# New order tables for the five engines of a batch loop, and separate places for nine late products

**Profile.** The page is one execution under the profiler, slowest core; times in us unless marked ns, Lnnn a source line. Parts: engine busy times, 40 slices in busy tenths (PEclk is TensorE's granted clock), DMA queues, the critical chain, the costliest instruction groups (busy, mean ns, idle before and its releaser), DMA issues.

```text
span 680.7 us, 13438 instructions; the slowest of 8 cores (672.5 to 680.7 us)
## 1 busy us (share of the span) xinstructions
PE 559.5 (82%) x3550; PEld 446.8 (66%) x3550; DVE 490.2 (72%) x1831; ACT 448.7 (66%) x1211; POOL 320.5 (47%) x577
## 2 busy tenths in 40 slices
PE   5979897888987987988988888888866595889994
PEld 4969885656776776766766666676654242776883
DVE  3423637889889999999999999997866245563435
ACT  2424358868878888788788788788762581727652
POOL 1202534576666666666766667666556002130001
PEclk9979999989989999999999999999988597889987
DMA  6391032321321322322322322322100000000001
GB/s 138 62 296 55 24 87 59 98 70 52 99 60 50 106 56 60 94 59 67 94 59 67 91 60 70 86 60 59 49 0 2 0 0 1 0 1 0 1 1 32
DMA packets 44924, 39.59 MB, mean 58 GB/s; under 512 B 9520, under 2 KB 39216, under 8 KB 44592
## 3 DMA queue, kind: packets, MB, share of 16 engines
q1 hardware_dynamic: 44848, 38.72, 21.3%
HBM read 13.00 MB, written 0.52 MB: 20 GB/s over the span
## 4 chain that ended last, share of the span: by engine, by line
DVE 28%; PE 25%; ACT 17%; issue 13%; POOL 10%; SPq 4%; DMA 1%; DVEq 1%; POOLq 0%; ACTq 0%
PE bank L1118 6%; PE bank L1037 4%; ACT Ex L680 4%; SPq L450 4%; DVE bn L1260 4%; POOL rs L516 4%; DVE bank L1326 3%; DVE n L1374 3%; DVE u L1384 3%; PE bank L908 3%; ACT L718 2%; ACT L715 2%; DVE bnH L1399 2%; ACT hT L715 2%; PE bank L879 2%
## 5 line engine op out<-in xcount | busy, mean ns | idle before, releaser
L680 ACT ACTIVATE Ex<-bank,nmax 128x256 f32<-128x256 f32 x256 | 119.5, 479 | 23.0 <-DVE nmax L1326 22.4
L1326 DVE CUSTOM_DVE_ANT_0 bank<-bank,MaskBias 128x256 f32<-128x256 f32 x256 | 102.3, 441 | 12.9 <-PE bank L943 12.0
L692 ACT ACTIVATE PTs<-bank 128x512 f32<-128x512 f32 x128 | 75.7, 604 | 19.9 <-PE bank L955 19.0
L955 PE MATMUL bank<-ident,Ex 128*128 128x128 f32 x512 | 73.2, 275 | 6.2 <-ACT Ex L680 2.6
L516 POOL TENSOR_TENSOR rs<-ve,nhalf 128x2 f32<-128x2 f32 x104 | 72.9, 701 | 8.3
L943 PE MATMUL bank<-Stack 96*128 96x256 f32 x256 | 65.9, 339 | 5.1 <-ACT Ex L680 3.6
L955 PEld LDWEIGHTS bank<-ident,Ex 128*128 128x128 f32 x512 | 58.9, 141 | 11.3 <-ACT Ex L680 9.7
L680 ACT ACTIVATION_READ_ACCUMULATOR Ex<-bank,nmax 128x1 f32 x256 | 53.9, 211 | 0.0
L515 POOL TENSOR_TENSOR ve<-mv,eps 128x2 f32<-128x2 f32 x104 | 20.3, 195 | 68.8 <-DVE mv L1263 67.9
L943 PEld LDWEIGHTS bank<-Stack 96*128 96x128 f32 x256 | 41.8, 190 | 12.3 <-issue 10.2
L1260 DVE BATCH_NORM_STATS2 bn<-u 128x6 f32<-128x128 f32 x192 | 46.6, 285 | 2.8
(11 more groups left out here) (236 smaller groups left out, 1444.2 us busy)
## 6 DMA issues: line engine op xcount, KB each, us to landing
Stack<-QK SPq DMA_DIRECT2D x384, 64.0 KB, 2.0
Xring<-in_x SPq DMA_DIRECT2D x16, 256.0 KB, 3.2
Hall<-in_xT SPq DMA_DIRECT2D x1, 2048.0 KB, 14.3
Hall<-in_xT SPq DMA_DIRECT2D x1, 1024.0 KB, 7.3
Wih<-in_L_gnn_WihT SPq DMA_DIRECT2D x4, 256.0 KB, 13.6
Whh<-in_L_gnn_WhhT SPq DMA_DIRECT2D x4, 256.0 KB, 13.8
Hall<-in_xT SPq DMA_DIRECT2D x1, 768.0 KB, 11.4
out_x<-u SPq DMA_DIRECT2D x2, 256.0 KB, 2.3
```

Source lines behind the costliest of these rows:

```text
L680: e = a.activation(Ex[h % 2][:, j, :], Sb[h % 2][:, j * N:(j + 1) * N], ACT.Exp, scale=-1.0, bias=nmax[:, h, j:j + 1], accum_out=rsum[par] ...
L692: a.activation(PTs[par][:, :, h, :], Pb[h % 2][:].rearrange("p (k n) -> p k n", k=J), ACT.Copy)\
L955: mm = pt.transpose(Pb[h % 2][:, k * N + j * P:k * N + (j + 1) * P], Ex[h % 2][:, j, k * P:(k + 1) * P], ident[:])
L1326: e = d.tensor_tensor_reduce(o, o, MaskBias[:, j, :], -1.0, LARGEST, ALU.add, ALU.min, nmax[:, h, j:j + 1])
```

**Old kernel.**

- time, median of 3: 685.0 us (684.54 to 685.9)
- the profiled execution: 682.45 us
- its span, slowest core (core 7): 680.7 us (other cores 672.5 to 678.7)
- busy: PE, DVE, ACT, POOL: 559.5 (82%), 490.2 (72%), 448.7 (66%), 320.5 us (47%)
- granted TensorE clock, mean: 0.949
- chain that ended last: DVE 28%, PE 25%, ACT 17%, issue 13%, POOL 10%

**Computes.**

```python
x = LN(x + L0(x, adj))
x = LN(x + L1(x, adj))
x = LN(x + L2(x, adj))
x = LN(x + L3(x, adj))

def L0(x, L, adjacency):
    eig = eigvalsh(L); L_norm = 2 * L / (eig[-1] + 1e-8) - I
    h = relu(LN((L_norm @ x) @ Wc + bc, g1, be1)); x1 = h + x
    q, k, v = heads(x1 @ Wq), heads(x1 @ Wk), heads(x1 @ Wv)      # 4 heads of 32
    o = softmax(where(adjacency > 0, q @ k.T / sqrt(32), -1e9)) @ v
    x2 = LN(x1 + o @ Wo + bo, g2, be2)
    return LN(x2 + gelu(x2 @ W1 + b1) @ W2 + b2, g3, be3)

def L1(x, A):
    agg = A_hat @ x
    h = relu(batchnorm(agg @ W1.T + b1))      # statistics over all 32 x 256 rows
    return batchnorm(h @ W2.T + b2)
```

**Modification.** All five tables of the loop are new. The late products no longer share one table for PE and ACT: each engine, Pool too, has places of its own. FIRST is empty. The last two batches go through GELU in one step as all others do, and one wait is added in P's step of batch 1. bnH takes offsets -18 and -17 in place of -13 and -12.

```diff
--- before.py
+++ after.py
@@ -68,38 +68,39 @@
 
 EARLY = (SQUARINGS + 1) // 2
 LATE_PAIRS = B // 2 - EARLY
-LATE_TURNS = {("x1t", 0): 2, ("v", 0): 2, ("x1t", 1): 1, ("S1", 0): 1, ("P0", 0): 1, ("P1", 0): 1, ("x1t", 2): 1}
-LATE_SUMS = {("rs1", 1): 1, ("f1", 1): 1, ("rs1", 2): 2, ("f1", 2): 1, ("x1b", 0): 2, ("x1b", 1): 1}
-
 
 
 ORDER_A = {
-    "PE": [("S2", -2), ("x2t", -4), ("PV", -3), ("agg", -6), ("l1", -7), ("v", -1), ("P1", -2), ("S3", -2),
-        ("x1t", 0), ("wo", -3), ("P2", -2), ("qk", 0), ("w1", -4), ("S1", -1), ("P3", -2), ("agg", -5), ("S0", -1),
-        ("x2t", -3), ("PV", -2), ("w1", -3), ("v", 0), ("S2", -1), ("wo", -2), ("P1", -1), ("P0", -1), ("S3", -1),
-        ("w2", -4), ("x1t", 1), ("w2", -3), ("S0", 0), ("qk", 1), ("P2", -1), ("P3", -1), ("l1", -6), ("S1", 0),
-        ("P0", 0)],
-    "ACT": [("P3", -4), ("P2", -4), ("agg", -7), ("S1", -3), ("x2t", -5), ("S0", -3), ("R", -4), ("gelu", -6),
-        ("v", -2), ("P1", -3), ("S2", -3), ("x1t", -1), ("P0", -3), ("S3", -3), ("qk", -1), ("P2", -3), ("S0", -2),
-        ("P3", -3), ("l1", -8), ("P0", -2), ("x2t", -4), ("S1", -2), ("R", -3), ("agg", -6), ("S2", -2), ("v", -1),
-        ("P1", -2), ("x1t", 0), ("l1", -7), ("S3", -2), ("qk", 0)],
-    "DVE": [("u3", -9), ("S1", -6), ("st3", -9), ("S2", -6), ("x1", -4), ("oT", -7), ("t4", -9), ("u4", -9),
-        ("st4", -9), ("S3", -6), ("u2", -7), ("st2", -7), ("t1", -3), ("rec", -6), ("lo", -4), ("n2", -7),
-        ("S1", -5), ("bnH", -13), ("S0", -5), ("x1", -3), ("st1", -2), ("u1", -1), ("bnH", -12), ("oT", -6),
-        ("S2", -5), ("t1", -2), ("u2", -6), ("st2", -6), ("S3", -5), ("st1", -1), ("u1", 0), ("n2", -6), ("u3", -8),
-        ("st3", -8), ("S0", -4), ("rec", -5), ("t4", -8), ("u4", -8), ("st4", -8), ("lo", -3)],
-    "POOL": [("rs3", -7), ("xb3", -7), ("rs4", -7), ("xn", -7), ("rs2", -5), ("R", -4), ("x2b", -6), ("f1", -1),
-        ("x1b", -3), ("xb3", -6), ("rs1", 0), ("f1", 0), ("rs2", -4), ("x1b", -2), ("rs1", 1), ("rs3", -6),
-        ("x2b", -5), ("R", -3), ("rs4", -6), ("xn", -6)],
-    "SP": [("ldx", 0), ("q0", -3), ("q2", -3), ("q3", -3), ("q0", -2), ("q1", -2), ("q2", -2), ("q3", -2), ("q1", -1)]}
-
-FIRST = {
-    "PE": [(("wo", B - 1), ("agg", B - 4)), (("w1", B - 2), ("agg", B - 3)), (("w2", B - 2), ("x2t", B - 1)),
-           (("l1", B - 3), ("agg", B - 2)), (("l1", B - 2), ("agg", B - 1))],
-    "ACT": [(("gelu", B - 2), ("agg", B - 3)), (("gelu", B - 1), ("l1", B - 4)), (("l1", B - 3), ("agg", B - 2)),
-            (("l1", B - 2), ("agg", B - 1))],
-    "POOL": [(("rs2", B - 1), ("xn", B - 3)), (("x2b", B - 1), ("rs3", B - 2))],
-}
+    "PE": [("S1", -3), ("P3", -4), ("agg", -7), ("S0", -3), ("x2t", -5), ("PV", -4), ("w1", -5), ("S2", -3),
+        ("v", -2), ("S3", -3), ("P0", -3), ("wo", -4), ("P1", -3), ("w2", -6), ("w2", -5), ("x1t", -1),
+        ("S0", -2), ("qk", -1), ("S1", -2), ("P3", -3), ("P2", -3), ("l1", -8), ("x2t", -4), ("PV", -3),
+        ("S2", -2), ("l1", -7), ("agg", -6), ("P0", -2), ("S3", -2), ("v", -1), ("P1", -2), ("wo", -3),
+        ("x1t", 0), ("w1", -4), ("qk", 0), ("P2", -2)],
+    "ACT": [("P1", -4), ("qk", -2), ("P2", -4), ("P3", -4), ("l1", -9), ("agg", -7), ("S1", -3), ("x2t", -5),
+        ("S0", -3), ("R", -4), ("gelu", -6), ("v", -2), ("S2", -3), ("P0", -3), ("x1t", -1), ("S3", -3),
+        ("P1", -3), ("qk", -1), ("P3", -3), ("P2", -3), ("S0", -2), ("x2t", -4), ("S1", -2), ("R", -3),
+        ("l1", -8), ("agg", -6), ("P0", -2), ("v", -1), ("S2", -2), ("x1t", 0), ("S3", -2)],
+    "DVE": [("oT", -7), ("t4", -9), ("x1", -4), ("u4", -9), ("S3", -6), ("st4", -9), ("u2", -7), ("t1", -3),
+        ("st2", -7), ("lo", -4), ("rec", -6), ("S1", -5), ("n2", -7), ("st1", -2), ("S0", -5), ("x1", -3),
+        ("bnH", -18), ("u1", -1), ("t1", -2), ("oT", -6), ("S2", -5), ("S3", -5), ("u2", -6), ("bnH", -17),
+        ("st2", -6), ("st1", -1), ("u3", -8), ("u1", 0), ("st3", -8), ("n2", -6), ("S0", -4), ("t4", -8),
+        ("rec", -5), ("u4", -8), ("lo", -3), ("st4", -8), ("u3", -7), ("S1", -4), ("st3", -7), ("S2", -4)],
+    "POOL": [("rs2", -7), ("R", -6), ("f1", -3), ("x1b", -5), ("rs1", -2), ("x2b", -8), ("f1", -2),
+        ("xb3", -8), ("rs2", -6), ("rs3", -8), ("x2b", -7), ("R", -5), ("x1b", -4), ("rs4", -8), ("xn", -8),
+        ("rs3", -7), ("xb3", -7), ("rs1", -1), ("rs4", -7), ("xn", -7)],
+    "SP": [("q3", -3), ("q0", -3), ("q2", -2), ("q3", -2), ("q0", -2), ("ldx", 0), ("q1", -2), ("q2", -1),
+        ("q1", -1)]}
+
+LATE = {
+    "PE": {("x1t", 0): 2, ("qk", 0): 1, ("v", 0): 1, ("x1t", 1): 1, ("qk", 1): 1, ("S2", 0): 1, ("qk", 2): 1,
+        ("PV", 0): 1},
+    "ACT": {("x1t", 0): 2, ("qk", 0): 1, ("v", 0): 1, ("x1t", 1): 1, ("qk", 1): 1, ("P0", 0): 1, ("qk", 2): 1,
+        ("v", 2): 1},
+    "POOL": {("f1", 0): 1, ("rs1", 1): 1, ("f1", 1): 1, ("f1", 2): 1, ("x1b", 0): 1, ("rs1", 3): 2,
+        ("R", 0): 1}}
+
+FIRST = {}
+
 
 
 
@@ -591,7 +592,7 @@
                     g.tensor_scalar(X[:, b, :, :], Xn[par][:], 1.0, 0.0, ALU.mult, ALU.add).then_inc(pool["save"], 1)
 
             bodies("POOL", {"rs1": rs1, "f1": f1, "x1b": px1, "R": rrep_, "rs2": rs2, "x2b": px2, "rs3": rs3,
-                                     "xb3": pxb3, "rs4": rs4, "xn": pxn}, LATE_SUMS,
+                                     "xb3": pxb3, "rs4": rs4, "xn": pxn}, LATE["POOL"],
                    lambda i: less_product(EARLY + i))
 
             g.wait_ge(bnorm, MV_H)
@@ -689,6 +690,7 @@
                     if b == 1:
 
                         a.wait_ge(pre["wm"], B // 2)
+                        a.wait_ge(pre["u"], B // 2)
                     a.activation(PTs[par][:, :, h, :], Pb[h % 2][:].rearrange("p (k n) -> p k n", k=J), ACT.Copy)\
                      .then_inc(act_PT[h], 1)
                 return step
@@ -709,7 +711,7 @@
 
 
                 wait(a, pe["w2"], b - par)
-                for i in range(2) if b < B - 2 else [par]:
+                for i in range(2):
                     a.wait_ge(pe["w1"], b - par + i + 1)
                     for c in range(HC):
                         e = a.activation(hT[i][:, c, :], Wb[i][:, c * N:(c + 1) * N], ACT.Gelu, bias=b1g[:, c:c + 1])
@@ -733,7 +735,7 @@
             for h in range(HEADS):
                 steps[f"S{h}"] = S(h)
                 steps[f"P{h}"] = Pt(h)
-            bodies("ACT", steps, LATE_TURNS, lambda i: evacuate_pre(*late_turn(i)))
+            bodies("ACT", steps, LATE["ACT"], lambda i: evacuate_pre(*late_turn(i)))
 
             a.wait_ge(bnorm, SC_H)
 
@@ -1026,7 +1028,7 @@
             for h in range(HEADS):
                 steps[f"S{h}"] = S(h)
                 steps[f"P{h}"] = Pt(h)
-            bodies("PE", steps, LATE_TURNS, lambda i: multiply(*late_turn(i)))
+            bodies("PE", steps, LATE["PE"], lambda i: multiply(*late_turn(i)))
 
 
             def mm2(c, par):
```

**Estimate beforehand.** VectorE was taken to set the pace in the batch loop. Waits -5.5 us, bnH -2.7, drain +2 and fill 0 were summed to -6 us, giving 679 us, range 668 to 691.

**After the run.** Run time went up by 0.8%.

| | before | after |
|---|---|---|
| median time | 684.36 us (20 runs) | 689.05 us (20 runs) |
| ratio to before | | 1.008 (95% interval 1.0062 to 1.0099) |
| span of the profiled execution, mean of the 8 cores | 676.8 us | 682.6 us |

The account below looks back on a forecast made before the run.

Parts of the forecast that it names:

- The fill keeps nine products in nearly the same stretch: 0.: In the fill, VectorE 41 of 50 us busy from 100 to 150 us: nine products stay in nearly the same stretch, 0 us.
- Both waits go: -5.5 us.: VectorE's waits before n2 and the reciprocal mostly go, 0.8 us per pair of batches, 11 us over 13 pairs, half booked.
- ACT and PE are new too: Reason for booking half of 11 us: ACT and PE have only some 15% to spare and their order is new.
- bnH leaves the loop: -2.7 us.: Two more odd batches of bnH, two 0.676 us instructions each, fall behind the loop into the drain's VectorE waits: -2.7 us.
- The drain: +2 us.: At the loop's end, hand-set early places are lost and the last GELU waits for w1 of batch 31: +2 us.
- The strongest way to the other side: S2 and S3 back to back on VectorE, ACT and PE run dry, +0.6 us per pair, 693 us; slower given 0.27.

**Why the prediction was wrong.**

The forecast was a sum of four terms and gave -6 us; by the profiled executions, mean of the eight cores, it came out at +5.7 (the spans differ by 5.8):

| | forecast | measured |
|---|---|---|
| the fill, u1 to t4 of batch 0 | 0 | +4.8 |
| the passes behind it up to t4 of batch 29, without bnH | -5.5 | -3.1 |
| bnH | -2.7 | -2.7 |
| the drain | +2 | +4.7 |
| ahead of the loop's first u1 and behind the loop | 0 | +2.0 |

u1, st1, t1 and x1 are the first four steps of a batch on VectorE, rs1 and f1 the steps of Pool between them, qk TensorE's products Q and K, S its score products, and t4 VectorE's first step of the batch's last layer norm. A pass over the tables handles two batches.

**The main cause: the first score product of the new kernel waits for its DMA.** In the fill TensorE stands still 3.5 us ahead of S of batch 0 on core 3 (3.4 to 4.2 us over the eight cores), and the pair of products behind it takes 2.3 us longer at the lower of its two clock levels, 1.2 in place of 2.4 GHz (granted 0.59 of full speed from 90 to 95 us, against 1.00 without the wait). It takes two parts of the change. The late product that now stands ahead of qk makes Q and K of batch 0 ready later, and it is then missing as work for TensorE while the copies run; and the new Sync table sends the copies of heads 2 and 3 first, so that head 0 waits for the last three of nine. With the copies of heads 0 and 1 of batch 0 put back ahead and nothing else, the kernel after went from 1.008 to 0.998 of before (interval 0.9963 to 0.9999), and the stretch from x1 to t4 of batch 0 from 65.6 to 59.3 us; with nothing but that late product put behind qk, to 1.002 and 61.3 us. The old order with all late products at the new places took 1.001, the new order with all of them at the old places 1.002, both without the wait.

**"The fill keeps nine products in nearly the same stretch: 0."** The forecast booked nothing for the fill, as it keeps nine late products. This is the step that failed and turned the sign. The fill lost 4.8 us: 3.8 between x1 and t4 of batch 0, and 1.0 ahead of it, because Pool's first late subtraction (1.3 us) now stands between rs1 and f1 of batch 0 (u1 to x1 took 5.9 us with the late work at its new places, in the old order too, and 4.9 us with it at the old ones). The 3.8 are the 6.3 us that came back with the two heads' copies, less 2.4 us by which the fill is otherwise shorter than before (59.3 against 61.7). The count of products in a stretch says nothing there; what counts is which of them stands ahead of a step that the first batch needs, and the forecast did not look at the table of the Sync queue at all.

**"Both waits go: -5.5 us."** The forecast took two waits of VectorE in each pass as gone and booked half of them. The waits for Pool's rstd and for the exponentials did go: 4.7 and 3.7 us of idle time in 250 us became 0.5 and 0. But in the eight full passes only 0.6 us came of it (the other 2.5 us of the 3.1 lie in the passes ahead of them and behind them, and no run shows their cause). VectorE's instructions became longer instead: t4 592 to 710 ns, t1 340 to 463, st1 283 to 424, and VectorE was busy 243.5 us of 250 in place of 233.8. These instructions have two inputs in SBUF, and they are lengthened while Pool reads SBUF. It can be seen on core 3 of the kernel after, where two instructions of t4 take 1.63 us beside Pool's two for x2b:

```profile
317.54 0.73 POOL L558 TENSOR_TENSOR x2b<-n,row_L_gnn_g 128x256 f32<-128x256 f32 x1
317.60 1.63 DVE L1376 SCALAR_TENSOR_TENSOR n<-u,mv,row_L_gnn_g 128x128 f32<-128x128 f32 x2
318.34 0.74 POOL L559 TENSOR_TENSOR x2b<-x2b,be2b 128x256 f32<-128x256 f32 x1
```

With Pool filling tiles in place of four of its reading instructions per batch, t4 took 342 ns in the old order and 349 in the new, t1 352 and 346, st1 284 and 295. So the waits were read rightly, and their worth was not: in each full pass the new order has 1.1 us less idle time on VectorE (1.8 to 0.7) and 1.0 us more busy time (24.1 to 25.1), waits exchanged for collisions of nearly the same size. With the fills it was 0.9 us faster in each pass than the old order. That this is close to the 0.8 us that the forecast had put on the waits is luck: 0.4 us of it was idle time and 0.5 busy time. The Trainium skill, page "SBUF — State Buffer", section "Who interferes with whom", says that a VectorE instruction with two SBUF inputs contends with a GpSimd instruction that reads SBUF and not with one that only writes it. The trace agrees: with two fills of 0.31 to 0.32 us each in place of each reading instruction of 0.73 us, t4 took 0.34 and 0.35 us. The half that was booked off for "ACT and PE are new too" was too little, and for another reason.

**"bnH leaves the loop: -2.7 us."** The forecast moved the bnH steps of two batches out of the loop into waits of VectorE in the drain. The size fits, though no run moved bnH alone. The two passes from t4 of batch 4 to t4 of batch 8 took 52.4 us before and 49.7 after, since bnH now starts two passes later, and its backlog ran in the drain, where VectorE afterwards still waited (core 3):

```profile
524.93 4.81 DVE L1401 BATCH_NORM_STATS2 bnH<-Hall 128x6 f32<-128x512 f32 x8
532.61 0.69 DVE L1401 BATCH_NORM_STATS2 bnH<-Hall 128x6 f32<-128x512 f32 x1 [2.86 <-ACT Hall L731]
```

**"The drain: +2 us."** The sign was right, the size not: 4.2 us between t4 of batches 29 and 31, and 0.5 behind. It rested on a misread row. The forecast read eight matmuls of w2 at 512.2 us as those of both last batches; they are those of one. On core 3 the kernel before runs w2 of batch 30 and of 31 apart:

```profile
509.80 1.91 PE L1007 MATMUL bank<-W,hT 128*128 128x128 f32 x8
...
515.49 1.13 PE L1007 MATMUL bank<-W,hT 128*128 128x128 f32 x8 [1.08 <-ACT hT L715]
```

and the kernel after runs both together, behind the shared GELU, so that u3 of batch 30, VectorE's step behind w2, starts 12.8 us behind t4 of batch 29 where it was 9.5:

```profile
511.82 3.03 PE L1009 MATMUL bank<-W,hT 128*128 128x128 f32 x16 [0.17 <-ACT hT L717]
513.90 0.42 DVE L1363 TENSOR_TENSOR u<-bank,x2b 128x256 f32<-128x256 f32 x1 [4.35 <-PE bank L1009]
...
516.28 1.61 DVE L1376 SCALAR_TENSOR_TENSOR n<-u,mv,row_L_gnn_g 128x128 f32<-128x128 f32 x2 [1.15 <-POOL rs L517]
```

The t4 of batch 30 then takes 1.61 us beside x2b on Pool; before it took 0.61. The drain was read from the traces alone. Every kernel with the new tables and Pool's reads took 21.2 to 21.3 us there, wherever the late products and the copies of batch 0 stood, and the old tables took 16.8 and 17.0. No run put the separate GELU or the steps of FIRST back, so which of them costs the 4.2 us is not shown.

**The strongest way to the other side** was named as VectorE's S2 and S3 back to back, with PE and ACT running dry, 0.6 us more per pair. It did not happen: the full passes took 25.8 us, before 25.9. Of the last row of the table above, 0.8 us ahead of the loop are scatter (three other kernels with the new tables took 0.7 to 1.0 us less there than the kernel before). The 1.2 us behind the loop stand in every kernel with the new tables (148 us against 147), and no run shows their cause.

**What to carry to other kernels.**

When a program's order changes, ask first what the very first item waits for, on every queue, the DMA queue too: copies for a head that is used late, sent ahead of those for one that is used first, showed no wait in full flow and cost 6 us in the fill here, as the idle TensorE also came back at half clock. And an engine's idle time is a gain only if its instructions keep their length: look at the mean duration of each group beside its waits, and ask which other engine reads SBUF at that moment.

**What the runs showed of the hardware that was not expected.**

- VectorE's instructions with two SBUF inputs were lengthened by Pool's reads to about twice: t4 337 ns at best, 810 ns in the median of all 64 in the kernel after. Taking away four of Pool's reading instructions per batch, at nearly equal Pool busy time, made the kernel 4% faster (0.9615 and 0.9586), with VectorE's busy time in 250 us at 228.4 and 230.7 us, where it was 233.8 and 243.5, though it got through more work in them.
- A pause of 3.5 us on TensorE was followed by 5 us of products at the lower clock (1.91 and 3.40 us for what takes 1.06 and 1.95). On all eight cores of the kernel after the pause ahead of S was 3.4 to 4.2 us; on seven S then took 0.79 or 0.80 us in place of 0.48, on one, behind 3.60 us, it took 0.51. On that one the stretch from x1 to t4 of batch 0 took 63.7 us, on the other seven 65.9 in the mean.
